# A two-layer attention and mixture-of-experts kernel: new places in the queues for K, Q, the score sets and the probability products

**Trace summary.** One profiled execution on the slowest core, in us unless ns is written; L12 is line 12 of the kernel. 1 busy time (PEld: TensorE's weight loads), 2 busy tenths in 40 slices (PEclk: granted clock), 3 DMA queues, 4 the chain that ended last, 5 costly groups with the idle time before them and its releaser, 6 DMA issues.

```text
span 2309.7 us, 27632 instructions
## 1 busy us (share of the span) xinstructions
PE 2017.4 (87%) x8784; PEld 926.5 (40%) x8784; DVE 1554.9 (67%) x2384; ACT 1648.1 (71%) x1742; POOL 619.6 (27%) x508
## 2 busy tenths in 40 slices
PE   6778889898898988677799899899898998999999
PEld 2223333343433333233344444444444443444456
DVE  5666666666656566676777877877777778776443
ACT  3356566565666566578789898988898888889932
POOL 1202222222231313111124133232231331422335
PEclk8678989898989899878899999999999999999999
DMA  4211332333232423121145254344453452544656
GB/s 132 73 62 51 102 105 83 106 96 107 83 123 79 125 69 94 32 66 43 39 146 177 78 173 130 117 147 127 132 166 96 137 172 84 178 118 141 180 163 204
DMA packets 153485, 262.03 MB, mean 113 GB/s; under 512 B 14912, under 2 KB 48576, under 8 KB 153344
## 3 DMA queue, kind: packets, MB, share of 16 engines
q1 hardware_dynamic: 152048, 259.07, 36.8%
q10 hardware_dynamic: 1296, 1.20, 0.2%
HBM read 241.73 MB, written 21.89 MB: 114 GB/s over the span
## 4 chain that ended last, share of the span: by engine, by line
PE 62%; DVE 18%; ACT 10%; issue 8%; DMA 1%; POOL 1%; SPq 0%; DVEq 0%; ACTq 0%; POOLq 0%
PE ps L864 13%; PE ps L791 9%; PE ps L854 8%; PE ps L762 8%; DVE mx L1166 7%; PE ps L856 6%; PE ps L855 6%; PE ps L732 5%; DVE sil L1269 2%; ACT pr L956 2%; DVE pr L1195 2%; ACT sil L1027 2%; PE ps L775 1%; ACT pr L962 1%; ACT L886 1%
## 5 line engine op out<-in xcount | busy, mean ns | idle before, releaser
L1166 DVE TENSOR_REDUCE mx<-ps 128x2 f32<-128x1024 f32 x512 | 625.6, 1222 | 304.4 <-PE ps L762 300.8
L639 POOL TENSOR_TENSOR sil<-sil,wbr 128x512 f32<-128x512 f32 x384 | 488.3, 1293 | 649.8 <-ACT sil L1027 355.6
L854 PE MATMUL ps<-hhi,wl 128*128 128x512 f32 x832 | 488.7, 587 | 56.8 <-DVE kst L1147 23.1
L864 PE MATMUL ps<-sil,wl 128*128 128x512 f32 x832 | 455.9, 630 | 2.3 <-DVE sil L1269 0.8
L1269 DVE TENSOR_TENSOR sil<-sil,ps 128x512 f32<-128x512 f32 x416 | 284.3, 683 | 204.4 <-PE ps L856 200.5
L954 ACT ACTIVATE pr<-ps 128x1024 f32<-128x1024 f32 x256 | 262.0, 1023 | 223.5 <-PE ps L768 222.5
L762 PE MATMUL ps<-kst,qst 32*128 32x512 f32 x1024 | 278.2, 537 | 158.2 <-DVE mx L1166 64.9
L1027 ACT ACTIVATE sil<-ps 128x512 f32<-128x512 f32 x416 | 248.9, 599 | 152.6 <-PE ps L856 144.2
L856 PE MATMUL ps<-hhi,wl 128*128 128x512 f32 x832 | 337.4, 406 | 0.0
L855 PE MATMUL ps<-hlo,wl 128*128 128x512 f32 x832 | 336.1, 404 | 0.0
L1195 DVE SCALAR_TENSOR_TENSOR pr<-pr,ps 128x1024 f32<-128x1024 f32 x256 | 310.1, 1211 | 29.1 <-ACT pr L956 28.8
(11 more groups left out here) (161 smaller groups left out, 1641.7 us busy)
## 6 DMA issues: line engine op xcount, KB each, us to landing
wl<-wsc SPq DMA_DIRECT2D x416, 320.0 KB, 3.0
wbr<-w_rows SPq DMA_DIRECT2D x320, 256.0 KB, 3.7
wsc<-sil SPq DMA_DIRECT2D x52, 256.0 KB, 3.6
sil<-in_ffg SPq DMA_DIRECT2D x13, 256.0 KB, 3.2
wsc<-in_ffd SPq DMA_DIRECT2D x13, 256.0 KB, 4.0
sil<-in_ffu SPq DMA_DIRECT2D x13, 256.0 KB, 3.7
pr<-in_xT SPq DMA_DIRECT2D x8, 256.0 KB, 2.6
xa<-in_xT SPq DMA_DIRECT2D x8, 256.0 KB, 3.3
```

Source lines behind the costliest of these rows:

```text
L639: nc.gpsimd.tensor_tensor(v, v, wbr[:, e % WBR, :], ALU.mult).then_inc(S["t_r"], 1)
L854: mm(m, w[0], hhi[:, p % 2, :], start=True, stop=False)
L864: mm(ps[:, B_ACC, :], wl[:, n % RING, 4, :].bitcast(F32), sil[:, sil_slot(n), :], start=(c == 0), stop=(c == CHUNKS[layer(p)] - 1)).then_i ...
L1166: ve.tensor_reduce(mx[:, n // PAIRS % 2, q, j:j + 2], ps[:, B_S:B_S + 2, :], AX.X, ALU.max).then_inc(S["s_red"], 1)
```

**Starting point.**

| what | value |
|---|---|
| median time | 2304.78 us |
| the profiled execution's own time | 2311.57 us |
| its span | 2309.7 us |
| TensorE busy | 2017.4 us (87%) |
| ScalarE busy | 1648.1 us (71%) |
| VectorE busy | 1554.9 us (67%) |
| GpSimd busy | 619.6 us (27%) |
| granted TensorE clock, mean | 0.932 |
| chain that ended last | PE 62%, DVE 18%, ACT 10%, issue 8% |

**Computes.**

```python
for l in (0, 1):
    h = layernorm(x) * (1 + ca) + sa
    q, k, v = split(h @ Wqkv)                    # 16 heads of 8
    s = q @ k.T * scale
    attn = softmax(s) if l == 0 else stablemax(s - max(s))
    # stablemax for t <= 0: 1 / (1 - t*(1 - t/2*(1 - t/3))), divided by its sum
    x = x + ga * ((attn @ v') @ Wproj + b)       # v' scales v per head in layer 0
    h = layernorm(x) * (1 + cb) + sb
    w = top_k weights of softmax(h @ router)     # k = 2 in layer 0, 4 in layer 1
    y = sum_e w_e * ((silu(h @ gate_e) * (h @ up_e)) @ down_e)
    x = x + gb * (y + shared expert in layer 1)
```

**Patch.** In layer 0 the K and Q projections move from late in the previous score run to its middle, the score sets get places of their own, `out_tr` and `route_exp2` move a little earlier, and the chunks are dealt (4, 4, 4, 4) instead of (4, 5, 4, 3). In layer 1 the score sets 3 to 7 are planned 0.35 to 0.52 us later, `proj`, `var` and `route5` slightly earlier. The place of the shifts is counted from the last score set, at the same distance as before. In layer 1 the product of an even quad takes the place just before that of the odd quad behind it, so that the two stand back to back.

```diff
--- before.py
+++ after.py
@@ -135,22 +135,23 @@
 
 
 
-PLAN = [{"k": -0.35, "q": -0.2, "score": 0.24, "score_step": 0.092, "shift": 0.5, "pv": 3.421, "out": 1.112,
-         "out_tr": 1.159, "v": 0.057, "a_tr": 0.2, "proj": 0.3, "mean": 0.433, "var": 0.586, "route": 0.754,
-         "route_exp2": 1.25, "route5": 1.29, "w_tr": 1.4, "gate": 0.01, "gate_step": 0.032, "up": 0.6,
-         "up_step": 0.182, "weigh": 3.0, "down": 2.8},
-        {"k": -0.607, "q": -0.5, "score": -0.4, "score_step": 0.115, "shift": 0.5, "ln": 0.493,
-         "ln_step": 0.128, "pv": 4.8, "out": 0.963, "out_tr": 0.9, "v": 0.204, "a_tr": 0.103, "proj": 0.126,
-         "mean": 0.317, "var": 0.514, "route": 0.66, "route5": 0.92, "w_tr": 1.042, "mean0": -3.675,
-         "var0": -3.356, "gate": 0.01, "gate_step": 0.038, "up": 0.356, "up_step": 0.064, "weigh": 1.24,
-         "down": 4.373},
-        {"score": 0.04, "score_step": 0.127},
-        {"gate": 0.252, "gate_step": 0.044, "up": 0.619, "up_step": 0.128, "weigh": 2.271, "down": 2.969},
+PLAN = [{"k": -0.62, "q": -0.474, "set0": 0.24, "set1": 0.332, "set2": 0.424, "set3": 0.516, "set4": 0.601,
+         "set5": 0.7, "set6": 0.792, "set7": 0.887, "shift": 0.84, "pv": 3.421, "out": 1.112, "out_tr": 0.647,
+         "v": 0.057, "a_tr": 0.2, "proj": 0.3, "mean": 0.433, "var": 0.586, "route": 0.754, "route_exp2": 1.21,
+         "route5": 1.29, "w_tr": 1.4, "gate": 0.01, "gate_step": 0.032, "up": 0.6, "up_step": 0.182,
+         "weigh": 3.0, "down": 2.8},
+        {"k": -0.607, "q": -0.5, "set0": -0.4, "set1": -0.285, "set2": -0.17, "set3": -0.045, "set4": 0.075,
+         "set5": 0.185, "set6": 0.3, "set7": 0.415, "shift": 2.7, "ln": 0.493, "ln_step": 0.128, "pv": 4.8,
+         "out": 0.963, "out_tr": 0.9, "v": 0.204, "a_tr": 0.103, "proj": 0.124, "mean": 0.317, "var": 0.5,
+         "route": 0.66, "route5": 0.896, "w_tr": 1.042, "mean0": -3.675, "var0": -3.356, "gate": 0.01,
+         "gate_step": 0.038, "up": 0.356, "up_step": 0.064, "weigh": 1.24, "down": 4.373},
+        {"score": 0.008, "score_step": 0.134},
+        {"gate": 0.252, "gate_step": 0.044, "up": 0.649, "up_step": 0.128, "weigh": 2.271, "down": 2.969},
         {"gate": 0.049, "gate_step": 0.111, "up": 0.208, "up_step": 0.112, "weigh": 4.915, "down": 2.809}]
 
 
 
-SPLIT = [(4, 5, 4, 3), (10, 10, 9, 7)]
+SPLIT = [(4, 4, 4, 4), (10, 10, 9, 7)]
 
 
 def place(p, c):
@@ -166,8 +167,9 @@
 def strips_at(g, u):
 
     w, d = window(g - LEAD)
-    z = PLAN[(g - LEAD) // HALF] if g - LEAD >= NG else PLAN[2]
-    return w + d * (z["score"] + z["score_step"] * u)
+    if g - LEAD < NG:
+        return w + d * (PLAN[2]["score"] + PLAN[2]["score_step"] * u)
+    return w + d * PLAN[(g - LEAD) // HALF]["set%d" % u] if u < PAIRS else strips_at(g, u - 1) + 1.8
 
 
 def program():
@@ -245,7 +247,7 @@
                 a = w + d * (z["ln"] + z["ln_step"] * k)
                 put(a, "ln", kq)
                 put(a + 2.2, "recip", kq)
-                a += z["pv"]
+                a = w + d * (z["ln"] + z["ln_step"] * (k | 1)) + z["pv"] - 0.05 * (1 - k % 2)
             put(a, "pv", kq)
         a = max(a + 1.2, w + d * z["out"])
         put(a, "o_copy", g)
```

**Predicted.** The prediction took TensorE to bound both stages, with ScalarE close behind in layer 1. From 2304.8 us it took 5 us for the pairing and 4 us for K and Q, giving 2296 us, range 2274 to 2316.

**Outcome.** New time over old: 0.991, so faster.

The changed kernel takes 2283.39 us (median of 4 runs, 2282.33 to 2287.86) against 2304.97 us before (median of 4 runs); the ratio is 0.991 (95% interval 0.9891 to 0.993).

What follows compares the result with a forecast made beforehand.

Steps and rivals of the forecast that it cites:

- two main steps: Moving K and Q in layer 0, 4 us saved, and pairing the probability products in layer 1, 5 us saved.
- K and Q give 4 us: Layer 0: K and Q about 6.4 us earlier, two matmuls and four evictions out of the stretch before the next group.
- The pairing saves 5 us: Layer 1: two merges in each of 32 groups make 10 us at most, of which 5 us should be saved.
- Its local price: Layer 1: a second product following at once saves the entry and exit of one group, 0.1 to 0.2 us.
- half of TensorE's saving reaches the end: Layer 1: of 10 us at most, 5 us pass through, with ScalarE's little slack and score matmuls held up.
- The even deal of chunks is neutral: Layer 0: the even split of chunks into four per group should be about neutral, adding nothing to the sum.
- The way to a slower kernel that was named: First group of each phase, with routing, gets a chunk more: 17 us added, 2317 us; slower by over 0.2%: 0.26.

**Why the prediction's total held although its two main steps did not.**

The forecast was 2296 us (range 2274 to 2316), and the kernel takes 2283.4 us, faster as forecast. The forecast was a sum: 4 us saved by moving K and Q, 5 us saved by the pairing, nothing from the rest. Measured one after the other, the parts are 27 us saved, 24 us lost and 18 us saved. That their sum lies within the range is luck.

The terms: a phase is the work of one batch row in one layer; it has four groups of four heads, and a group has eight score sets, each of which waits for VectorE's row maxima and for ScalarE. A probability product is the product of the attention probabilities with V, and the pairing sets those of layer 1 two and two back to back.

- **The main cause is the new place of K and Q in layer 0.** With their two numbers changed alone the kernel takes 2281.2 us against 2310.0 us beside it (ratio 0.9884, 27 us), and a phase of layer 0 takes 103.9 instead of 109.2 us. Before, K and Q stood behind the fifth and the seventh score set of a group, and TensorE had little between the first ones: it was busy for 1.16 and then 0.67 us of two stretches of 2 us, the granted clock fell to 0.50 (1.2 GHz), and it stayed there for 10 us in one group and 7 us in the next; probability products took 1.94 instead of 1.06 us. K and Q now stand behind the second and the fourth set. The mean clock in the layer went from 0.92 to 0.98 with this edit alone. In the changed kernel with K and Q put back the ratio is 1.0041, 30 us over the changed one's 0.991.
- **"K and Q give 4 us" was mis-sized sevenfold.** It was right that the move fills score waits. It was priced as a few matmuls and evictions that leave a busy stretch, and the granted clock of 0.91, which the forecast itself quoted for this stretch, was taken as given. Rows at 2 us around one group would have shown where it fell and what stood before the fall.
- **Clock or order?** Both. With 56 useless matmuls in the gaps of the kernel before, the clock was 1.00 and the kernel took 2299.6 us (ratio 0.9958): more work, less time. That is at least 2.1 us per phase for the clock. Yet a clock like that of K and Q moved alone (0.98) does not bring their phase of 103.9 us: with one such matmul per group in the kernel before the clock was 0.98 and the phase 108.8 us, and with K and Q put back in the changed kernel they were 0.97 and 107.0 us. So up to some 3 us of K and Q's 5.3 are the order, by which VectorE waits less for score matmuls (61.0 us over three phases before, 32.4 with K and Q moved alone, 39.6 with them put back, 46.2 with the 56 added matmuls). The split is not sharper than that: an added matmul cost 0.5 us of its own where K and Q had been moved (28 of them: ratio 0.9942 against 0.9884), and if it costs as much in the old order, the clock's part is larger. The Trainium skill, page "TensorE: Matmul & The Clock Gate", in its table of terms, puts the loss at the throttled time times one minus the clock's ratio. A mean clock of 0.92 over 109.2 us is 17.5 us at half clock, so by that page the loss would be an estimated 8.7 us per phase. No run here gave back so much: the whole change won 5.4 us, and 6.6 us without the pairing.
- **"The pairing saves 5 us" had the wrong sign.** Its local price was right: a pair saves about 0.19 us of TensorE's time, between 0.1 and 0.2 as estimated. But the pairing alone made the kernel 1.0% slower (2329.5 us), and the changed kernel without it takes 2257.6 us (ratio 0.9805). The step that failed is that half of TensorE's saving reaches the end: the forecast saw that a pair holds up the score matmuls, and put that at no more than the other half. In the first group of each phase the first product of a pair was what TensorE did ahead of VectorE's routing. Without it the wait for VectorE is 4.25 instead of 3.25 us. The clock behind the wait is 1.2 GHz, as it mostly was before, and now two products run in it instead of one: the pair takes 3.64 us where the single product took 1.93, and ScalarE waits 2.21 instead of 0.48 us to copy the output. With the pairing left out in that group alone, the kernel took 0.31% more than before instead of 1.02%, and a phase of layer 1 took 158.5 us, against 160.5 with all pairs and 157.5 with none. So two of the three microseconds are this mechanism. The third is lost in the other groups, 0.2 to 0.6 us in each, where the score sets behind a pair start later: over five phases score matmuls waited 34.4 us for VectorE's cubic in that kernel, against 20.6 us before.
- **"The even deal of chunks is neutral"** was not tested by itself. All edits other than K, Q and the pairing give 0.8% together (0.9805 against 0.9884), about 18 us, of which none was in the sum. The traces show 11.8 us of that up to the first output copy of layer 1, of which 10.1 us are there by the end of the first phase, and about 1 us in each phase of layer 1. Three traces with the same order in layer 0 reached its end at 929.4, 923.0 and 920.9 us, so this division is rough. Which edit brings the gain stays open. The way to a slower kernel that was named, a chunk more beside the routing, did not come true: the phases became no longer (102.6 us with all other edits, against 103.9 with K and Q moved alone).
- **The steps in a row:** K and Q take the ratio from 1 to 0.9884, the remaining edits to 0.9805, and the pairing back up to 0.991. The pairing's 1.05% here and its 1.02% on top of the kernel before agree, so its loss hardly depends on the other edits.

**What to carry to other kernels.**

A mean granted clock below 1 is a symptom with an address: look at rows of a few microseconds, find what the matmul engine did just before the fall, and move work that doesn't depend on the wait into that gap. A step that looks free to delay may be the one that keeps the engine at work ahead of another engine's long stretch, so before two steps are joined to save a switch, look at what is left ahead of the longest wait of the period. Price each half of a change by itself: here moving K and Q won 27 us and the pairing lost 24.

**What the runs showed of the hardware that was not expected.**

- The clock fell without one long gap: in layer 0 the longest single wait before the fall was 2.08 us, with score matmuls on both sides.
- The same order need not meet the same clock. Behind a wait of 3.25 us in layer 1 the product took 1.59 to 1.94 us in five phases of the kernel before, and 1.94, 1.51, 1.06, 1.94 and 1.51 us in those of the kernel with pairing in three groups of four, where that group is ordered alike. That kernel ranged from 2302.3 to 2321.1 us in 10 runs, with a mean granted clock of 0.939 in the fastest and 0.925 in the slowest.
- Useless matmuls that the trace shows at 1.12 us each, 56 of them, made a kernel 0.4% faster by holding the clock at 1.00, while 28 of them in a kernel whose clock was already 0.98 cost 0.6%.
- Two groups of four products of 32 columns took 1.86 us back to back, against 0.99 us for one until the next matmul: little of a product's 0.99 us is the switch.
